# A graph layer: a ring of 64 gathered tiles instead of 32, three feature buffers instead of four, no gathers of padding

## The diff under test

The ring has 16 groups of four tiles in place of 8, so GpSimd may be 64 tiles ahead of the turning. The indices of four quads (16 units) are loaded at once and later ones a quad at a time. A tile with no real edge in it isn't gathered, one that is partly padding is gathered for its real edges alone, and the waits of TensorE count accordingly. The features have three buffers, the load of unit u + 3 being issued in unit u.

```diff
+QRING = 4 * NG
+EAHEAD = 3
+IDXQ = 4
+def gathered(u, g, j):
+    first = (u % NSUP * SUP + j * NG + g) * T + u // NSUP * P
+    return min(max(E - first, 0), P)
+def tiles_before(n):
+    return sum(gathered(k // NG, k % NG, j) > 0 for k in range(n % QRING, n + 1, QRING) for j in range(GRP))
...
-        qsrc = sb("qsrc", [P, RING, GRP, F])
+        qsrc = sb("qsrc", [P, QRING, GRP, F])
...
-        idx_sb = sb("idx_sb", [P, QUAD, SUP], I32)
+        idx_sb = sb("idx_sb", [P, IDXQ, QUAD * SUP], I32)
...
+            r = (NG * u + g) % QRING
             for j in range(GRP):
-                r = (NG * q + g) % RING
-                pool.indirect_dma_start(out=qsrc[:, r, j, :], out_offset=None, in_=q_tab,
+                n = gathered(u, g, j)
+                at = u % QUAD * SUP + g * GRP + j
+                if n > 0:
+                    pool.indirect_dma_start(out=qsrc[0:n, r, j, :], out_offset=None, in_=q_tab,
...
-            for q in range(QUAD):
-                sp.dma_start(idx_sb[:, q, :], idx[q]).then_inc(idx_in[q], 16)
+            sp.dma_start(idx_sb[:, :, :].rearrange("p k n -> p (k n)"), idx[:, 0:IDXQ * QUAD * SUP]
+                         ).then_inc(idx_first, 16)
...
-        ea_sb = sb("ea_sb", [P, QUAD, SUP * P])
+        ea_sb = sb("ea_sb", [P, EAHEAD, SUP * P])
...
-                if not isinstance(h, int) or h > 0:
-                    sp.wait_ge(qs_turned, NG * (u - QUAD + 1))
-                    sp.dma_start(idx_sb[:, q, :], idx[bass.ds(u, 1), :, :].rearrange("a p n -> (a p) n")
-                                 ).then_inc(idx_in[q], 16)
+                if q == 0 and 2 <= h < NQUAD - 2:
+                    k = (h + 2) % IDXQ
+                    sp.wait_ge(qs_turned, NG * QUAD * (h - 1))
+                    sp.dma_start(idx_sb[:, k, :], idx[:, (h + 2) * QUAD * SUP:(h + 3) * QUAD * SUP]
+                                 ).then_inc(idx_in[k], 16)
...
                 for g in range(NG):
-                    need(pool, qs_turned, NG * u + g - RING + 1)
+                    need(pool, qs_turned, NG * u + g - QRING + 1)
                     pool.sem_inc(pool_turns, 1)
-                    fetch_sources(pool, q, g)
+                    fetch_sources(pool, u, g)
...
-                pe.wait_ge(q_in[r], 16 * GRP * (2 * h + w + 1))
+                pe.wait_ge(q_in[r], 16 * tiles_before(n))
...
-            def load_features(u, q):
-                need(act, k_ready, NG * (u - QUAD) + NG)
+            def load_features(u):
+                need(act, k_ready, NG * (u - EAHEAD) + NG)
...
-                    if g == 2 and (not isinstance(h, int) or h < NQUAD - 1):
-                        load_features(QUAD * (h + 1) + q, q)
+                    if g == 2 and QUAD * h + q + EAHEAD < NCOL:
+                        load_features(QUAD * h + q + EAHEAD)
```

More of the change, by code:

```diff
@@ L114, in gnn_kernel @@
         pool_turns = sem("pool_turns")
-        qsrc = sb("qsrc", [P, RING, GRP, F])
-        q_in = [sem(f"q_in{r}") for r in range(RING)]
+        qsrc = sb("qsrc", [P, QRING, GRP, F])
+        q_in = [sem(f"q_in{r}") for r in range(QRING)]
         st = sb("st", [P, RST, HALF, ROW])
         st_in = [sem(f"st_in{r}") for r in range(RST)]
-        idx_sb = sb("idx_sb", [P, QUAD, SUP], I32)
-        idx_in = [sem(f"idx_in{q}") for q in range(QUAD)]
+        idx_sb = sb("idx_sb", [P, IDXQ, QUAD * SUP], I32)
+        idx_first = sem("idx_first")
+        idx_in = [sem(f"idx_in{k}") for k in range(IDXQ)]
         bases_in = sem("bases_in")
@@ L129, in gnn_kernel, with fetch_sources @@
         cont_pen = sb("cont_pen", [P, 1])
-        def fetch_sources(pool, q, g):
+        def fetch_sources(pool, u, g):
+            r = (NG * u + g) % QRING
             for j in range(GRP):
-                r = (NG * q + g) % RING
-                pool.indirect_dma_start(out=qsrc[:, r, j, :], out_offset=None, in_=q_tab,
-                                        in_offset=bass.IndirectOffsetOnAxis(
-                                            ap=idx_sb[:, q, g * GRP + j:g * GRP + j + 1], axis=0)
-                                        ).then_inc(q_in[r], 16)
+                n = gathered(u, g, j)
+                at = u % QUAD * SUP + g * GRP + j
+                if n > 0:
+                    pool.indirect_dma_start(out=qsrc[0:n, r, j, :], out_offset=None, in_=q_tab,
+                                            in_offset=bass.IndirectOffsetOnAxis(
+                                                ap=idx_sb[0:n, u // QUAD % IDXQ, at:at + 1], axis=0)
+                                            ).then_inc(q_in[r], 16)
         def fetch_results(pool, k):
@@ L157, in node_pass @@
         "ident", "wk_sb", "bk_col", "heads", "node_col", "nid", "ramp", "tri", "shifts"))
-    bases, fix_i, whole_pen, cont_pen, pa_tab, idx, idx_sb, idx_in = (env[k] for k in (
-        "bases", "fix_i", "whole_pen", "cont_pen", "pa_tab", "idx", "idx_sb", "idx_in"))
+    bases, fix_i, whole_pen, cont_pen, pa_tab, idx, idx_sb, idx_first = (env[k] for k in (
+        "bases", "fix_i", "whole_pen", "cont_pen", "pa_tab", "idx", "idx_sb", "idx_first"))
     x_v, q_v, v_v, q_tab, near_tab = (env[k] for k in ("x_v", "q_v", "v_v", "q_tab", "near_tab"))
@@ L562, in edge_pass @@
         "bases", "last_i", "has", "fix_i", "whole_pen", "cont_pen"))
-    idx_sb, idx_in, qsrc, q_in, fetch_sources, fetch_results = (env[k] for k in (
-        "idx_sb", "idx_in", "qsrc", "q_in", "fetch_sources", "fetch_results"))
+    idx_sb, idx_first, idx_in, qsrc, q_in, fetch_sources, fetch_results = (env[k] for k in (
+        "idx_sb", "idx_first", "idx_in", "qsrc", "q_in", "fetch_sources", "fetch_results"))
     q_tab, idx, ea, state, state_u, near_tab, pa_tab = (env[k] for k in (
@@ L630, in edge_pass @@
         near_in = [sem(f"near_in{q}") for q in range(QUAD)]
-        ea_in = [sem(f"ea_in{q}") for q in range(QUAD)]
+        ea_in = [sem(f"ea_in{k}") for k in range(EAHEAD)]
         pa_in = [sem(f"pa_in{q}") for q in range(QUAD)]
@@ L748, in unit @@
                 u = QUAD * h + q
-                pool.wait_ge(idx_in[q], 16 * (h + 1))
+                if h < IDXQ:
+                    pool.wait_ge(idx_first, 16)
+                else:
+                    pool.wait_ge(idx_in[h % IDXQ], 16 * (h // IDXQ))
                 for g in range(NG):
-                    need(pool, qs_turned, NG * u + g - RING + 1)
+                    need(pool, qs_turned, NG * u + g - QRING + 1)
                     pool.sem_inc(pool_turns, 1)
-                    fetch_sources(pool, q, g)
+                    fetch_sources(pool, u, g)
             for r in range(QB):
@@ L790, in keys @@
                 n = NG * (QUAD * h + q) + m
-                p, g = (q + m // NG) % QUAD, m % NG
+                u, g = n // NG, n % NG
+                p = u % EAHEAD
                 if g == 0:
-                    pe.wait_ge(ea_in[p], 16 * (h + (q + m // NG) // QUAD + 1))
+                    pe.wait_ge(ea_in[p], 16 * (u // EAHEAD + 1))
                 need(pe, kd_ready, n - 1)
@@ L810, in turn @@
                 n = NG * (QUAD * h + q) + m
-                r, w = slot(q, m)
+                r = n % QRING
                 need(pe, prods_ready, n - 1)
-                pe.wait_ge(q_in[r], 16 * GRP * (2 * h + w + 1))
+                pe.wait_ge(q_in[r], 16 * tiles_before(n))
                 for j in range(GRP):
@@ L952, in finish_unit @@
                 store(v, b)
-            def load_features(u, q):
-                need(act, k_ready, NG * (u - QUAD) + NG)
-                act.dma_start(ea_sb[:, q, :], ea[bass.ds(u, 1), :, :].rearrange("a p n -> (a p) n")
-                              ).then_inc(ea_in[q], 16)
+            def load_features(u):
+                need(act, k_ready, NG * (u - EAHEAD) + NG)
+                act.dma_start(ea_sb[:, u % EAHEAD, :], ea[bass.ds(u, 1), :, :].rearrange("a p n -> (a p) n")
+                              ).then_inc(ea_in[u % EAHEAD], 16)
             def unit(h, q):
@@ L981, in _ @@
             env["nodes_done"](act)
-            for q in range(QUAD):
-                load_features(q, q)
+            for u in range(EAHEAD):
+                load_features(u)
             act.wait_ge(ones_ready, 3)
@@ L1533 @@
         "x": padded(g["x"], NPAD, 0),
-        "idx": by_unit(src).transpose(3, 0, 4, 2, 1).reshape(NCOL, P, SUP),
+        "idx": by_unit(src).transpose(4, 3, 0, 2, 1).reshape(P, NCOL * SUP),
         "dst_ext": np.concatenate([np.concatenate([np.full(G, -G, dst.dtype), dst])[:EPAD].reshape(P, T)[:, 0:G],
```

## The program it belongs to

```python
# N = 12500 nodes, E = 212500 edges sorted by dst, F = 128 = 8 heads x 16
h = relu(layernorm(x))
q, v = h @ Wq.T + bq, h @ Wv.T + bv          # by node
k = edge_attr @ Wk.T + bk                    # by edge
qs, qd = q[src], q[dst]                      # src is random, dst is sorted
in_m, out_m, diag_m = sum(qs*k), sum(qd*k), sum(qs*qd)       # by head
score = (softmax(in_m) + softmax(out_m) + softmax(diag_m)) * distance**lam   # softmax over the edges of one dst
out = x + leaky_relu(segment_sum(score * v[dst], dst) @ Wo.T + bo, 0.1)
```

## Where the time went without the edit

| | before |
|---|---|
| time, median of 3 runs | 2371.37 us (2371.07 to 2371.96) |
| span of the profiled execution | 2370.1 us |
| GpSimd busy | 1694.6 us (71%) |
| its gathers of source rows | x1664, 1590.9 us, mean 956 ns |
| VectorE busy | 1819.8 us (77%) |
| TensorE busy, matmuls | 1790.9 us (76%) |
| ScalarE busy | 917.9 us (39%) |
| loads of features | x104, 1024.0 KB each, 6.2 us to landing |

### Profiler output for the unedited kernel

One profiled execution on the slowest core, in us unless ns is written; L12 is line 12 of the kernel. 1 busy time (PEld: TensorE's weight loads), 2 busy tenths in 40 slices (PEclk: granted clock), 3 DMA queues, 4 the chain that ended last, 5 costly groups with the idle time before them and its releaser, 6 DMA issues. The chain is left out here.

```text
span 2370.1 us, 38721 instructions
## 1 busy us (share of the span) xinstructions
PE 1790.9 (76%) x11148; PEld 1099.0 (46%) x11148; DVE 1819.8 (77%) x3163; ACT 917.9 (39%) x1931; POOL 1694.6 (71%) x1775
## 2 busy tenths in 40 slices
PE   5568778887877787778777777787778787777377
PEld 4534444454444444444444444444444444444155
DVE  7569877787877778787777787877778787778556
ACT  8124434443444344434334334444434343343112
POOL 0647777777777777777777777777777777777375
PEclk9789988888999889999989898989988988898677
DMA  6788877776777777777776777777777777774345
GB/s 229 225 280 259 263 222 223 219 231 212 232 227 231 226 230 231 228 227 229 229 225 211 225 237 217 236 226 223 229 219 233 224 232 227 229 229 121 110 146 170
DMA packets 392243, 522.72 MB, mean 221 GB/s; under 512 B 80797, under 2 KB 300321, under 8 KB 378722
## 3 DMA queue, kind: packets, MB, share of 16 engines
q1 hardware_dynamic: 299922, 228.18, 32.1%
q10 hardware_dynamic: 35664, 179.21, 21.3%
q0 software_dynamic: 56448, 112.85, 17.9%
HBM read 435.41 MB, written 84.57 MB: 219 GB/s over the span
## 5 line engine op out<-in xcount | busy, mean ns | idle before, releaser
L135 POOL DMA_INDIRECT qsrc<-q_tab,idx_sb x1664 | 1590.9, 956 | 541.6 <-issue 525.8
L806 PE MATMUL qd_ps<-onehot,window 128*128 128x128 f32 x3328 | 527.2, 309 | 136.7 <-DVE onehot L1019 128.1
L912 ACT COPY kq<-qd_ps 128x512 f32<-128x512 f32 x416 | 242.7, 583 | 883.7 <-PE qd_ps L806 865.5
L806 PEld LDWEIGHTS qd_ps<-onehot,window 128*128 128x128 f32 x3328 | 475.0, 220 | 209.6 <-issue 200.1
L815 PE MATMUL qs_ps<-ident,qsrc 128*128 128x128 f32 x1664 | 282.4, 297 | 311.4 <-DMA qsrc<-q_tab,idx_sb 311.0
L1033 DVE TENSOR_TENSOR prod<-qs_ps,kq 128x1024 f32<-128x1024 f32 x416 | 506.1, 1217 | 3.7 <-PE qs_ps L815 2.5
L795 PE MATMUL k_ps<-ea_sb,wk_sb 128*128 128x512 f32 x832 | 491.1, 676 | 11.3 <-DMA ea_sb<-in_ea 11.3
L1029 DVE SCALAR_TENSOR_TENSOR prod<-k_ps,bk_col,kq 128x512 f32<-128x512 f32 x416 | 310.1, 746 | 114.0 <-PE lg_ps L785 99.2
L815 PEld LDWEIGHTS qs_ps<-ident,qsrc 128*128 128x128 f32 x1664 | 203.3, 151 | 396.8 <-issue 386.1
L785 PE MATMUL lg_ps<-prod,heads 128*32 128x384 f32 x3328 | 365.4, 512 | 1.1 <-DVE prod L1033 1.1
L906 ACT ACTIVATE kq<-k_ps,bk_col 128x512 f32<-128x512 f32 x416 | 285.6, 687 | 206.4 <-PE k_ps L795 205.2
(11 more groups left out here) (170 smaller groups left out, 1161.5 us busy)
## 6 DMA issues: line engine op xcount, KB each, us to landing
ea_sb<-in_ea ACTq DMA_DIRECT2D x104, 1024.0 KB, 6.2
window<-q_tab SPq DMA_DIRECT2D x1664, 64.0 KB
state<-rows ACTq DMA_DIRECT2D x104, 576.0 KB
near_sb<-near_tab SPq DMA_DIRECT2D x104, 512.0 KB
pa_sb<-pa_tab SPq DMA_DIRECT2D x104, 258.0 KB, 7.9
qsrc<-q_tab,idx_sb POOLq DMA_INDIRECT x1664
xs<-in_x SPq DMA_DIRECT2D x15, 448.0 KB, 5.6
q_tab<-qs SPq DMA_DIRECT2D x14, 448.0 KB, 2.5
```

The costliest lines, as they stand in the source:

```text
L135: pool.indirect_dma_start(out=qsrc[:, r, j, :], out_offset=None, in_=q_tab, in_offset=bass.IndirectOffsetOnAxis(ap=idx_sb[:, q, g * GRP + ...
L806: t = nc.tensor.matmul(qd_ps[:, at], window[:, r, j, :], onehot[:, m % 2, at], start=True, stop=True)
L912: nc.scalar.copy(kq[:, m % 2, 1, :], qd_ps[:, :]).then_inc(qd_copied, 1)
```

## Measured

Change in run time: -0.95%.

| | before | after |
|---|---|---|
| time, median | 2371.66 us (2371.07 to 2372.61, 4 runs) | 2347.69 us (2345.42 to 2350.5, 4 runs) |
| ratio, 95% interval | | 0.9905 (0.9891 to 0.9919) |
| span of the profiled execution | 2370.1 us | 2348.7 us |
| first turned tile | 140.6 us | 137.8 us |
| last gather begins | 2196.7 us | 2167.7 us |

The kernel became faster, by 24.0 us of medians, where 30.9 us had been forecast. The median lies just inside the range of 2335 to 2348 us, at its upper edge; the ratio times the time of before, 2349 us (2346 to 2352), lies just outside it.

The account below looks back on a forecast made before the run. The prediction took GpSimd to bound the edge pass, at one gathered tile every 1.25 us. It summed 2371.4 - 27.4 (start wait) - 3.7 (padding) = 2340.3 us and predicted 2340.5 us, between 2335 and 2348 us.

Parts of the forecast that it names:

- The main cause: Start of the edge pass: GpSimd's 27.38 us standstill after 32 tiles goes with 64 places, 27.4 us less.
- A deeper ring does nothing in the steady part: Steady edge pass: a buffer can't raise its filling engine's rate; both engines go at 32 tiles in 40 us.
- The contention that was held up as the way to a slower kernel: Whole run: 22 more early gathers and catch-up load DMA queues; gathers 965 ns, 35 us, about 2375 us; slower 0.02.
- Three feature buffers cost nothing: Feature loads: over two units, some 40 us, remain for a load landing in 6.2 us; no cost.
- GpSimd paces everything up to its last gather: Edge pass to its end: GpSimd sets the pace until 2196.7 us; TensorE turns its last tile 5.1 us later.
- three padding tiles: Last row of edges: 3 of its 13 tiles fall away, 3 x 1.25 = 3.7 us less.

Follow-up runs that it names:

- the second comparison: The changed kernel measured once more without an edit, against the kernel before at 2369.66 us: 2343.83 us, ratio 0.9885 (0.9867 to 0.9903).

## Review

### Why the prediction was right in its cause and too high in its size

**The main cause.** The gain is the wait of GpSimd for a free place in the ring before the other engines begin with the edges. GpSimd, which issues one gather every 1.25 us and sets the pace of the edge pass, stood still for 27.38 us after 32 tiles; with 64 places it doesn't stand still at all, and its 33rd gather begins at 116.10 us instead of 142.41 us. With the ring of 32 put back and all else kept, the kernel took 2367.26 us beside 2371.91 us of the kernel before, and a stretch of 21.8 us was back; with the ring of 64 it took 2343.83 us beside 2369.66 us. With 48 places, and with four feature buffers, the stretch was 6.79 us and the time 2350.48 us beside the same 2371.91 us.

**A deeper ring does nothing in the steady part: right.** The typical gather stayed at 944 ns, TensorE still waited 285.4 us for gathered tiles (311.0 us before), and both engines went at 32 tiles in 40 us once the stock was used up, near 400 us. Without the gathers of one unit in the middle, 16 tiles, the profiled span was 20.9 us shorter than without those of the last unit: 1.25 us a gather (20.0 us for 16) is what the steady part pays. The Trainium skill, "DMA: Bandwidth & Descriptors", section "SWDGE vs HWDGE vs iDMA", says that for DMAs issued from GpSimd, indirect ones included, a core of GpSimd computes the descriptors in software. The trace agrees in so far as GpSimd is occupied for 944 ns by the typical gather, whatever stock there is; what it does in that time no run here shows.

**The contention that was held up as the way to a slower kernel: it didn't come.** The forecast's way to a slower kernel was that more early gathers and the quicker catch-up load the DMA queues, so that a gather takes 965 ns. By the first turn 50 gathers had begun in place of 32, and TensorE then turned 36 to 40 tiles in 40 us; the typical gather stayed at 944 ns, and the first turned tile came 2.7 us earlier, not later.

**Three feature buffers cost nothing: right, and they even help at the start.** With three buffers the first turned tile was at 135.6 to 138.7 us in six profiles, with four at 140.55 and 140.57 us in two. TensorE waits there for the first windows of q[dst], 3.9 to 5.7 us with three buffers and 7.4 and 8.5 us with four; one load of 1 MB less is issued beside them. That it is this load which makes room is the likely reading and was only argued. With the ring of 64 the earlier start is worth nothing, since GpSimd no longer waits for it; with a ring of 32 it shortened the idle stretch by 5.5 us. So beside a kernel that has the other parts of the change, the ring by itself is worth less than 27.4 us: 16.3 and 18.9 us at the last turned group, by the two profiles of the changed kernel.

**The step that failed: "GpSimd paces everything up to its last gather", with everything behind it taken as fixed.** The sum took 27.4 us for the wait at the start and 3.7 us for three padding tiles, and carried these 31.1 us whole to the end. In the profiled pair the span fell by 21.4 us. The runs showed instead that in this pair VectorE sets the pace of the last 10 or 11 of the 416 groups, and that the stage behind them has more than one length. The 9.7 us between are these:

- 1.25 us: the third padding tile is the very last gather, and nobody waits for it. TensorE's last wait for a gather is for group 404 of 416 (405 before); behind it the groups wait for VectorE, which has extra work for the whole graph there. Without 15 gathers of the last unit the kernel had a ratio of 0.9889 (0.9869 to 0.9909), like the changed kernel's 0.9905 and 0.9885. With the padding gathered again the time, 3.4 us longer, is too coarse to tell two tiles from three, but in that profile, too, TensorE waits for no gather behind group 404.
- 0.3 us: the stretch of 27.38 us contains the gap of 0.30 us that lies before every gather. Only 27.1 us of it could go.
- 1.2 us: at tile 1620, the first of group 405, GpSimd was thus 28.4 us ahead instead of 29.6. It had lost 0.8 us of that before the 33rd gather: the first began 0.16 us later, and one near 101 us took 2.47 us where one near 103 us had taken 1.90 us. The other 0.4 us went in the long run behind. In the other profile of the changed kernel that early gather took 1.51 us and the lead at tile 1620 was 30.2 us, so this is scatter of one execution.
- 1.8 us: from there to the last turned group the lead fell from 28.4 to 26.6 us, where the pace passes from GpSimd to VectorE. This too varies: from group 405 to 415 TensorE took 51.3 to 54.2 us over eight profiles, and in four of them it still waited for gathers in groups 409 to 415.
- 5.1 us: behind the last turned group the kernel before took 168.7 us and the changed one 173.8 us, with nothing in that part of the kernel changed. The second-last large projection of the output pass ran in 3.35 + 3.35 us instead of 1.77 + 1.83 us, the two levels of TensorE's clock, 1.2 and 2.4 GHz; before the slower one TensorE's transposes already took 1.70 us in place of 1.00. Over the eight profiles the stage took 167.5 to 169.1 us five times and 171.7 to 173.9 us three times; the long ones, and only they, have this projection at the lower clock throughout, and one of them is the kernel with the small ring put back. So it isn't the ring that brings it.

All but the first two vary from one execution to the next, and no run ties them to the change. The four runs of the changed kernel spread over 2345.42 to 2350.5 us, and the one with this trace is the slowest of them; the medians differ by 24.0 us, and by 25.8 us in the second comparison. The right sum for the likeliest case is thus 27.1 + 2.5 = 29.6 us at most, and a stage of 170 us behind it which comes out in more than one length. The range should have reached to about 2352 us: 2371.4 - 29.6 = 2341.8 us, with 5 us for a long last stage and as much for scatter of the gathers and of VectorE's end. Of the 6.9 us by which the gain of the medians fell short of the forecast, the first two terms above explain 1.5 us. Why the measured medians stay a further 4 to 6 us short of 29.6 us, when the kernel before meets the same scatter, isn't settled: its one profile here has a short last stage, and one profile doesn't say how often that is so.

On the clock, the Trainium skill, "TensorE: Matmul & The Clock Gate", section "Part 1: The HAM clock gate (the "warmup" mystery)", says that what decides the level isn't aligned with the kernel's start, so the point of change differs from run to run. These traces are in keeping with this: the same instructions took 1.77 us in one execution and 3.35 us in another. But TensorE's idle time before them wasn't the same either (4.78 and 5.46 us), and no run here separates the two.

### What to carry to other kernels

A deeper ring is worth the time in which the engine that fills it stands still for want of a place, and nothing more: look for that stretch in the producer's own timeline, count how long the new depth lets it go on, and check that the consumers have time to catch up. A saved instruction of the pacing engine counts only ahead of the last place where somebody waits for it; find that place in the list of waits before you add the last items to the sum, and in more than one profile, since it moves (from group 404 to the last one, 415, here). And before a shift at the start is carried to the end, see whether the last stage has one length: where it hangs on TensorE's clock, put its spread into the range.

### What the runs showed of the hardware

Some gathers are far longer than 944 ns: the longest takes 3.82 us in every profile, and it falls into VectorE's unpacking of words in the last units. In the changed kernel's first profile, GpSimd's timeline and VectorE's at the same place:

```profile
2138.15 2.33 POOL L153 DMA_INDIRECT qsrc<-q_tab,idx_sb  x1 [0.30 <-issue]
2140.78 3.82 POOL L153 DMA_INDIRECT qsrc<-q_tab,idx_sb  x1 [0.30 <-issue]
```

```profile
2137.55 1.78 DVE L1182 TENSOR_TENSOR bits<-word_i,shifts 128x1584 int32<-128x1584 int32 x1
2139.37 0.99 DVE L1186 TENSOR_SCALAR bits<-bits 128x1584 int32<-128x1584 int32 x1
2140.39 3.46 DVE L1189 TENSOR_TENSOR_SCAN runs<-inside,bits 128x1584 f32<-128x1584 f32 x1
```

The long gather begins within the scan of 3.46 us and ends 0.75 us behind it. That isn't chance. Over the eight profiles 37 gathers take more than 1.5 us, four or five in each. Every one overlaps a VectorE instruction that goes through 1584 or 1664 elements in each of the 128 partitions, and ends at nearly the same distance behind it: 0.75 or 0.76 us behind the scan (8 times), 0.12 us behind the one-input instruction of 0.99 us which follows the two-input one (8 times), and 0.81 or 0.82 us behind the two-input instructions alone (21 times). So a gather that runs into one of these instructions ends only behind it. It isn't their size alone: the gather that begins at 100.83 us in the changed kernel's first profile ends at 103.30 us, inside a reduction of 1664 elements that lasts from 102.52 to 104.41 us. The lengths of the early one (1.51 us in one profile, 2.47 us in another) differ with the place at which it runs into the same VectorE instruction, and this is one way in which VectorE's timing scatters GpSimd's lead. What the two engines share no run here shows; none moved or removed these instructions.
